# Cross attention in tiles of four heads by 32 keys, with four probability tiles added before the sum over keys

### What does this kernel compute?

```python
# B: 16 heads of 8, attn_mask over (query, key), key_padding_mask over (batch, key)
q = (query @ Wq.T + bq).reshape(B, Tq, H, DK)
k = (key @ Wk.T + bk).reshape(B, Tk, H, DK)      # Tk = 154
v = (value @ Wv.T + bv).reshape(B, Tk, H, DK)
scores = einsum('bqhd,bkhd->bhqk', q, k) / sqrt(DK)
scores = where(masked, -inf, scores)
attn = softmax(scores)
out = einsum('bhqk,bkhd->bqhd', attn, v) @ Wo.T + bo
# E: the same with a causal mask and a scale of 1/sqrt(Tk)
```

### What does the change do?

Each tile now holds 32 keys of each of the 4 heads, so that partition p of every tile belongs to head p // 32. DVE adds the `pt` of tiles 0 to 3 into `acc`, and PE multiplies `vmask` only with `acc` and with the `pt` of tile 4. To have the tiles in that order, `kbd` is written in another order, and the values, the transposed masks, the key columns and `vmask` are made in four quarters of 32 partitions each. The wrapped copies of the masks and of the context (`KW` and the second half of `ctxT`) are gone.

```diff
 pe_X_context
-            for j in range(NPER):
-                ins = matmul(o, flat[:, j * P % KP:j * P % KP + P], w[k + "_v"], ...)
+            for j in range(NPER):
+                for h in range(HG):
+                    ins = matmul(o[GR * h:GR * (h + 1), :], ctxT[:, GR * j:GR * (j + 1)], w[k + "_v"],
+                                 ..., tile_position=(0, GR * h))
 pe_X
-                                           kbd[rows, hp * 2 * KP:(hp + 1) * 2 * KP], ...
+                                           kbd_h[rows, 2 * hp:2 * hp + 2, :, :], ...
             def values(j):
-                sums = vmask[:, j, :]
-                for what in ((1, 0) if j == NPER - 1 else (0, 1)):
-                    for g in range(NG4):
-                        if what == (1 if j == NPER - 1 else 0):
-                            pe.wait_ge(s["exp"], ...)
-                        matmul(ps[cols, 6 + what, :], sums if what else vs[:, j, cols], pt{j % 2}{g}, ...)
+                for g in range(NG4):
+                    if j < NPER - 1:
+                        pe.wait_ge(s["exp"], both(k, b) * NPER * NG4 + NG4 * j + g + 1)
+                    matmul(ps[cols, 6, :], vs[:, j, cols], pt{j % 2}{g}, ...)
                 ins.then_inc(s["pv"], 1)
+            def sums():
+                for j in (0, NPER - 1):
+                    for g in range(NG4):
+                        pe.wait_ge(s["acc"], ...) if j == 0 else pe.wait_ge(s["exp"], ...)
+                        matmul(ps[GR * g:GR * (g + 1), 7, :], vmask[:, j, :], pt{j % 2}{g} if j else acc{g}, ...)
             for j in range(NPER):
                 if j + 1 < NPER:
                     keys(j + 1); shift(j + 1); hide(j + 1)
+                else:
+                    sums()
                 values(j)
 act_X
                 if j >= 2:
                     act.wait_ge(s["pv"], both(k, b) * NPER + j - 1)
+                    act.wait_ge(s["acc"], both(k, b) * NACC + NG4 * max(j - 3, 0) + g + 1)
 dve_X
+            for j in range(1, NPER - 1):
+                for g in range(NG4):
+                    dve.wait_ge(s["exp"], both(k, b) * NPER * NG4 + NG4 * j + g + 1)
+                    if j > 1:
+                        dve.wait_ge(s["acc"], both(k, b) * NACC + NG4 * (j - 2) + g + 1)
+                    nc.vector.tensor_tensor(acc{g}, pt{j % 2}{g}, acc{g} if j > 1 else pt0{g}, ALU.add)
             dve.wait_ge(s["pv"], both(k, b) * NPER + NPER)
 pe_masks (once)
-                    ins = matmul(ps[:, 2 + j, i * P:(i + 1) * P], amask[:, i, at:at + P], identb[:, :], ...)
+                    for h in range(HG):
+                        ins = matmul(ps[GR * h:GR * (h + 1), 2 + j, i * P:(i + 1) * P], amask[:, i, keys], identb[:, :], ...)
...
-                nc.tensor.matmul(o[:, 0:P], xmask[:, 0, at:at + P], ...); matmul(o[:, P:KP], xmask[:, 1, at:at + P], ...)
-                for b in range(B): matmul(ps[:, 1, 480 + ...], kmask[:, b, at:at + P], identb[:, 0:1], ...)
+                for h in range(HG):
+                    the same three, each into 32 partitions
 pool_X
-            nc.gpsimd.tensor_tensor(kbd as (h k), kt to (HG, KP), m4 to (HG, KP), ALU.mult)
+            nc.gpsimd.tensor_tensor(kbd_h as (h j k), kt to (HG, NPER, GR), m4 to (HG, NPER, GR), ALU.mult)
 pool_prepare
-            nc.gpsimd.tensor_copy(xmask[:, :, KP:KW], xmask_in[:, :, 0:KW - KP])
-                ins = nc.gpsimd.tensor_scalar(mask[:, :, KP:KW], given[:, :, 0:KW - KP], MASKED, None, ALU.mult)   # twice
 load_ctx: one transfer of the context in place of two; vmask: eight small transfers in place of one
```

More of the change, by code:

```diff
@@ L23 @@
 GR = P // NG4
-KW = 256
+KW = KP
 MASKED = -1e30
@@ L163, in decoder @@
         tmp = sb("tmp", [P, S])
-        ctxT = sb("ctxT", [P, 2, KP])
+        ctxT = sb("ctxT", [P, KP])
         onehot = sb("onehot", [P, NT, P])
@@ L176, in decoder @@
         amaskT = rot[:, 0:3, :].rearrange("p a n -> p (a n)")[:, 0:NPER * S // 2].bitcast(BF16).rearrange("p (j q) -> p j q", q=S)
-        ARENA = 11296
+        ARENA = 12000
         arena = sb("arena", [P, ARENA])
@@ L215, in decoder @@
         XA["B"] = XA["E"] = {n: sem(f"s_x_{n}") for n in (
-                "kv", "kt", "vrep", "kbd", "vs", "qp", "qt", "mask", "sc", "top", "mt", "mT", "mTc", "st", "exp", "pv", "o")}
+                "kv", "kt", "vrep", "kbd", "vs", "qp", "qt", "mask", "sc", "top", "mt", "mT", "mTc", "st", "exp", "acc", "pv", "o")}
         NXH = 2 * NT
+        NACC = (NPER - 2) * NG4
         used[0] = 0
@@ L229, in decoder @@
         kbd = TX["kbd"]
+        kbd_h = kbd.rearrange("p (j h k) -> p h j k", j=NPER, h=HG)
         vs = TX["vs"].rearrange("p (c n) -> p c n", c=NPER)
@@ L238, in decoder @@
         assert used[0] <= X_END
+        used[0] = X_END + NT * P
+        TX.update(**{f"acc{g}": cut(S) for g in range(NG4)})
+        assert used[0] <= ARENA - E1 * P
         used[0] = X_END + NT * P
@@ L435, in pe_X_context @@
             s = XA[k]
-            pe.wait_ge(SH[DH[k][0]]["ctx"], b * 32 + 32)
-            flat = ctxT[:, :, :].rearrange("p a n -> p (a n)")
-            nc.tensor.matmul(ps[:, XBANK[k], 0:KP], w[k + "_k"], flat[:, 0:KP], start=True, stop=True).then_inc(s["kv"], 1)
+            pe.wait_ge(SH[DH[k][0]]["ctx"], b * 16 + 16)
+            nc.tensor.matmul(ps[:, XBANK[k], 0:KP], w[k + "_k"], ctxT[:, :], start=True, stop=True).then_inc(s["kv"], 1)
             for j in range(NPER):
                 o = ps[:, XBANK[k] + 1 + j // 4, (j % 4) * P:(j % 4 + 1) * P]
-                ins = nc.tensor.matmul(o, flat[:, j * P % KP:j * P % KP + P], w[k + "_v"], start=True, stop=True)
+                for h in range(HG):
+                    ins = nc.tensor.matmul(o[GR * h:GR * (h + 1), :], ctxT[:, GR * j:GR * (j + 1)], w[k + "_v"],
+                                           start=True, stop=True, tile_position=(0, GR * h))
             ins.then_inc(s["kv"], 1)
@@ L462, in scores @@
                     ins = nc.tensor.matmul(ps[:, bank + g, 0:2 * KP], q_t[rows, i * P:(i + 1) * P],
-                                           kbd[rows, hp * 2 * KP:(hp + 1) * 2 * KP], start=True, stop=k0 == KS,
+                                           kbd_h[rows, 2 * hp:2 * hp + 2, :, :], start=True, stop=k0 == KS,
                                            skip_group_check=True, tile_position=(GR * g, 0))
@@ L498, in values @@
             def values(j):
-                sums = vmask[:, j, :]
-                for what in ((1, 0) if j == NPER - 1 else (0, 1)):
+                for g in range(NG4):
+                    if j < NPER - 1:
+                        pe.wait_ge(s["exp"], both(k, b) * NPER * NG4 + NG4 * j + g + 1)
+                    cols = slice(GR * g, GR * (g + 1))
+                    ins = nc.tensor.matmul(ps[cols, 6, :], vs[:, j, cols], TX[f"pt{j % 2}{g}"],
+                                           start=(j == 0), stop=(j == NPER - 1), skip_group_check=True,
+                                           tile_position=(0, GR * g))
+                ins.then_inc(s["pv"], 1)
+            def sums():
+                for j in (0, NPER - 1):
                     for g in range(NG4):
-                        if what == (1 if j == NPER - 1 else 0):
+                        if j == 0:
+                            pe.wait_ge(s["acc"], both(k, b) * NACC + NACC - NG4 + g + 1)
+                        else:
                             pe.wait_ge(s["exp"], both(k, b) * NPER * NG4 + NG4 * j + g + 1)
[L504 to L508, removed]
+                        nc.tensor.matmul(ps[GR * g:GR * (g + 1), 7, :], vmask[:, j, :],
+                                         TX[f"pt{j % 2}{g}"] if j else TX[f"acc{g}"], start=(j == 0), stop=(j == NPER - 1),
+                                         skip_group_check=True, tile_position=(0, GR * g))
             for n in range(NXH):
@@ L600, in dve_X @@
                 dve_G_pick(dve, ch, b - 1)
+            for j in range(1, NPER - 1):
[3 more added lines that the diff above has]
+                        dve.wait_ge(s["acc"], both(k, b) * NACC + NG4 * (j - 2) + g + 1)
+                    nc.vector.tensor_tensor(TX[f"acc{g}"], TX[f"pt{j % 2}{g}"], TX[f"acc{g}" if j > 1 else f"pt0{g}"], ALU.add)\
+                        .then_inc(s["acc"], 1)
             dve.wait_ge(s["pv"], both(k, b) * NPER + NPER)
@@ L623, in pool_X @@
             pool.wait_ge(s["kt"], both(k, b) + 1)
-            nc.gpsimd.tensor_tensor(kbd.rearrange("p (h k) -> p h k", h=HG), TX["kt"].unsqueeze(1).to_broadcast([P, HG, KP]),
-                                    m4.unsqueeze(2).to_broadcast([P, HG, KP]), ALU.mult).then_inc(s["kbd"], 1)
+            nc.gpsimd.tensor_tensor(kbd_h, TX["kt"].rearrange("p (j k) -> p j k", j=NPER).unsqueeze(1).to_broadcast([P, HG, NPER, GR]),
+                                    m4.unsqueeze(2).unsqueeze(3).to_broadcast([P, HG, NPER, GR]), ALU.mult).then_inc(s["kbd"], 1)
             pool.wait_ge(s["vrep"], both(k, b) + 1)
@@ L680, in pe_masks @@
             for j in range(NPER):
```

(36 more changed lines are left out.)

### What does the profiler show before the change?

The page is one execution under the profiler, slowest core; times in us unless marked ns, Lnnn a source line. Parts: engine busy times, 40 slices in busy tenths (PEclk is TensorE's granted clock), DMA queues, the critical chain, the costliest instruction groups (busy, mean ns, idle before and its releaser), DMA issues.

```text
span 1642.9 us, 43728 instructions
## 1 busy us (share of the span) xinstructions
PE 1404.0 (85%) x17627; PEld 873.3 (53%) x17639; DVE 954.7 (58%) x2511; ACT 759.9 (46%) x1942; POOL 240.2 (15%) x219
## 2 busy tenths in 40 slices
PE   5888888696499999999958999898989998899855
PEld 3343443393267666766643467445644565346545
DVE  4364644323477776877733676656764776567632
ACT  1313132251266665766622277225734474337534
POOL 3011210123030030110001200021001200030035
PEclk9989999798699999999978999898998999999968
DMA  9600000023230100100022000000000000000021
GB/s 330 234 17 1 18 1 7 17 61 97 77 144 4 25 21 10 36 4 17 4 57 68 1 2 1 5 13 2 2 5 11 4 1 1 1 14 2 2 89 52
DMA packets 57655, 59.72 MB, mean 36 GB/s; under 512 B 27869, under 2 KB 43104, under 8 KB 56304
## 3 DMA queue, kind: packets, MB, share of 16 engines
q1 hardware_dynamic: 54640, 51.63, 10.0%
q0 software_dynamic: 2528, 5.27, 1.0%
q10 hardware_dynamic: 288, 0.03, 0.0%
HBM read 33.22 MB, written 24.14 MB: 35 GB/s over the span
## 4 chain that ended last, share of the span: by engine, by line
PE 72%; DVE 14%; issue 4%; ACT 3%; DMA 2%; SPq 2%; POOL 2%; ACTq 0%; POOLq 0%; DVEq 0%
PE ps L1136 7%; PE ps L1524 6%; PE ps L1543 5%; PE ps L259 5%; PE ps L505 5%; PE ps L1557 4%; PE ps L1116 4%; PE ps L1126 4%; DVE arena L592 4%; PE ps L1157 4%; PE ps L1512 3%; PE ps L479 3%; PE ps L1171 2%; PE ps L1566 2%; PE ps L807 2%
## 5 line engine op out<-in xcount | busy, mean ns | idle before, releaser
L1269 DVE TENSOR_REDUCE nmax<-ps 128x1 f32<-128x512 f32 x256 | 166.7, 683 | 57.9 <-PE ps L1126 57.3
L1599 ACT ACTIVATE arena<-ps,arena 128x512 f32<-128x512 f32 (+3 forms) x256 | 135.3, 531 | 117.4 <-DVE arena L1662 109.1
L1662 DVE TENSOR_REDUCE arena<-ps 128x1 f32<-128x512 f32 (+3 forms) x256 | 124.3, 487 | 76.5 <-PE ps L1528 74.8
L1229 ACT ACTIVATE arena<-ps,nmax 128x512 f32<-128x512 f32 x172 | 119.0, 692 | 82.4 <-DVE nmax L1269 81.2
L1543 PE MATMUL ps<-sqc,arena 128*128 128x128 f32 x640 | 108.6, 292 | 20.0 <-DVE arena L1670 19.8
L1277 DVE COPY arena<-ps 128x512 f32<-128x512 f32 x128 | 88.0, 687 | 37.8 <-PE ps L1136 36.2
L592 DVE TENSOR_REDUCE arena<-ps 128x8 f32<-128x1232 f32 x64 | 88.9, 1437 | 30.1 <-PE ps L467 30.1
L1670 DVE TENSOR_SCALAR arena<-arena 128x512 f32<-128x512 f32 (+3 forms) x256 | 100.8, 394 | 9.1
L259 PE MATMUL ps<-identb 128*128 128x512 bf16 x366 | 104.8, 450 | 1.4 <-DVE kcol L713 1.4
L1524 PE MATMUL ps<-arena 64*128 64x384 f32 (+3 forms) x512 | 106.0, 493 | 0.0
L604 DVE RECIPROCAL arena<-ps 128x128 f32<-128x128 f32 x8 | 7.7, 958 | 160.7 <-PE ps L505 160.7
(11 more groups left out here) (357 smaller groups left out, 2658.9 us busy)
## 6 DMA issues: line engine op xcount, KB each, us to landing
xs_d<-onehot SPq DMA_DIRECT2D x4, 2560.0 KB, 23.9
cw<-in_cw SPq DMA_DIRECT2D x2, 2048.0 KB, 13.0
rv<-in_rv SPq DMA_DIRECT2D x2, 1536.0 KB, 19.4
late<-in_gw SPq DMA_DIRECT2D x3, 1024.0 KB, 10.9
arena<-gs_d SPq DMA_DIRECT2D x23, 129.0 KB, 2.1
onehot<-q_s SPq DMA_DIRECT2D x96, 8.0 KB
arena<-xs_d SPq DMA_DIRECT2D x23, 64.0 KB, 1.8
xs_d<-arena SPq DMA_DIRECT2D x23, 64.0 KB, 1.6
```

Of the source, the lines that this page charges most:

```text
L1229: nc.scalar.activation(PB[k % 6], ps[:, k % 5, :], ACT.Exp, bias=nmax[:, u:u + 1], accum_out=rsum[:, b % 2, u:u + 1]).then_inc(SD["exp"], 1)
L1269: nc.vector.tensor_reduce(nmax[:, k % NU:k % NU + 1], ps[:, k % 5, :], AX.X, ALU.max, negate=True)\
L1599: nc.scalar.activation(TF["p%d" % (n % 2)][:, h * S:h * S + wd], ps[:, FSB[n % 2][h], 0:wd], ACT.Exp, bias=TF["nmax"][:, k4:k4 + 1], accum ...
L1662: nc.vector.tensor_reduce(TF["nmax"][:, k4:k4 + 1], ps[:, FSB[n % 2][h], 0:wd], AX.X, ALU.max, negate=True)\
```

### What were the times without the change?

| what | value |
|---|---|
| time, median of 3 | 1642.51 us |
| the profiled execution's own time | 1644.7 us |
| its span | 1642.9 us |
| PE busy | 1404.0 us (85%) |
| DVE busy | 954.7 us (58%) |
| ACT busy | 759.9 us (46%) |
| POOL busy | 240.2 us (15%) |
| share of PE in the chain that ended last | 72% |
| of that, PE at L505 / L479 | 5% / 2% |
| DVE at L592 in the chain | 4% |

### What did the forecast say?

The prediction took PE to bound the loop over key tiles. From 1642.5 us it took 23.3 us for shorter steps and added 6 us for projections and 8 us for masks: about 1633 us, between 1624 and 1642 us.

### Did it help?

The edit hardly moved the run time (-0.48%).

The kernel with the change takes 1637.59 us (median of 17 runs, 1631.72 to 1644.59); the kernel before, run beside it, 1644.76 us. The ratio is 0.9952, with a 95% interval of 0.9941 to 0.9964: 7.9 us less, between 5.9 and 9.7. The prediction said 1633 us, 9.5 us less, in a range that holds the time. That the sum came out near is partly luck: one of its terms was six times too large, and two losses, a round trip between PE and ACT and a lower granted clock, were not in it.

What follows compares the result with a forecast made beforehand.

Steps and rivals of the forecast that it cites:

- PE as the bound, three steps shorter per pass: Key-tile loop: dropping three of five vmask groups shortens three steps by 0.97 us each, 23.3 us less over 8 passes.
- A step of E at 2.55 us: Second cross attention's key-tile loop: a step falls from 3.52 us to 2.55 us, still over ACT's 2.42 us.
- The additions on DVE as free: Twelve additions a pass on idle DVE, 2.4 to 2.7 us per four, end before PE finishes tile 3's values; counted nothing.
- The narrow matmuls at 14 us: Values' projections and mask preparation: many added narrow matmuls at 0.068 us each cost 6 us plus 8 us.
- 6 us for the values' projections: Values' projection goes from 10 to 40 matmuls, 1.5 us more in each of 8 passes, about half hidden.
- 8 us for the masks: Masks, made once before the first pass, go from 20 to 80 and 35 to 125 matmuls: 8 us more.
- its slow case: Narrow matmuls at 0.12 us each: projections add 29 us, masks 16 us, ending about 1664 us; slower by over 0.2%: 0.10.

### Why was the prediction right in its range, and which terms were wrong?

Main cause. PE sets the pace in both cross attentions, and three of five groups of matmuls with the ones matrix were taken off it in each of 8 passes (one pass for each of 4 batches in each attention). The profiles show a pass of the first cross attention (B) at 19.16 us in place of 21.72 us, 2.56 us less, with no time at half clock in either. A pass of the second (E) takes 18.95 us in place of 20.85 us, 1.90 us less, with 5 us at half clock in both. With the new tiles but all five groups of sums a pass of B stays at 21.72 us and the kernel at 0.9992 of before, so it is the sums that made the passes shorter. That is 4 x 2.56 + 4 x 1.90 = 17.8 us, of which 7.9 us arrived.

The largest part of the rest is a lower granted clock: its mean is 0.9196 with the change and 0.9254 before, and within the kernels 0.01 of clock goes with 10.5 us, which makes 6.1 us. The mask stage in front of the first pass took 2.4 us more in the profiles (7.64 us in place of 5.29 us), though the timed runs of the new tiles alone show no such loss (1.3 us less, interval 4.6 less to 2.0 more). Together 17.8 - 2.4 - 6.1 = 9.3 us, inside the measured 5.9 to 9.7 us. This account is good to a few us only. About 0.0008 of the lower clock is arithmetic, as 18 us at full clock are gone from the mean. Without that part the sum is 10.2 us, and without the mask stage also it is 12.6 us, so that 1 to 5 us of the loss have no proven owner.

- PE as the bound, three steps shorter per pass. Right, and seen in every profile. The size was 23.3 us, at 0.97 us a step. In B the step went from 4.11 to 3.25 us, 0.86 us less, since the values group ahead of a change of tile shape takes 1.00 us and not 0.89 us.
- A step of E at 2.55 us. Wrong: it takes 2.95 us. The forecast compared PE's sum with ACT's 2.42 us and left out that the scores rotate over six banks, so that PE waits for the second exponential of the step before. With a seventh bank the step took 2.67 us and the inner waits were gone. This and the 0.11 us took 5.5 us from the 23.3 us.
- The additions on DVE as free. Right, within the 3 us that the runs can tell. With the additions beside five sums the kernel took 1.0010 of before, without them 0.9992, and a pass of B 21.75 us beside 21.72 us; with 8 of 12 additions left out the change kept its time (0.9967 beside 0.9961) and its clock (0.9187 beside 0.9196). A group of four additions took 2.50 us, inside the 2.4 to 2.7 us of the forecast.
- The narrow matmuls at 14 us: 6 us for the values' projections, 8 us for the masks. This is the step that failed most. It priced them in a row, at 0.068 us each, from matmuls of 64 columns. (At that price the 90 more of the second mask part would be 6.1 us and not about 5 us, and in its slow case, at 0.12 us each, the masks would be 18 us more and not 16 us.) Four matmuls on 32 columns each run beside one another: 40 records took 2.36 us where 10 full ones took 2.34 us, and 80 took 2.32 us where 20 did. The Trainium skill, "TensorEngine Tiling (Array Packing)", Key Properties, states that different tiles can load weights and multiply in parallel; the trace agrees. Only the second mask part grew, by about 2.2 us. With the new tiles alone the kernel took 0.9992 of before (0.9972 to 1.0012). The forecast had the counter-evidence in hand: the eight records of a vmask group in the kernel before, 0.59 us each, held PE for 0.97 us together.
- The clock. Not in the forecast at all. Behind each pass PE is half idle while DVE takes reciprocals, and then the granted clock falls from 2.4 to 1.2 GHz: behind the second pass of B, from the first reciprocal to the fall, PE was busy for 2.00 of 3.87 us in the kernel before and for 1.50 of 2.87 us in the kernel after. With the change the falls came longer, 6.9 us in place of 3.4 us in that place, and 12.2 us in place of none in the last pass of E. The same places show in two separate profiles of the change. A kernel that also left out 8 of the 12 additions has the second place and not the first. Which pass of E holds how much differs between the three profiles of kernels with five sums, so the four passes are better taken together: 29 us at half clock in each of the three profiles with two sums, and 14 to 22 us in those with five. Over all runs the two kernels with two sums and six banks ran at 0.919 to 0.920, those with five sums at 0.923 to 0.926, with or without additions. Ten dummy matmuls in each pass, added to the change where PE waits for the reciprocals, raised the clock from 0.9196 to 0.9325 and lowered the time from 0.9961 to 0.9848 of before. The Trainium skill, "TensorE: Matmul & The Clock Gate", What's actually happening, puts it that "the default state is throttled, and activity releases the throttle"; that agrees with the dummy matmuls.

So the forecast of 9.5 us less and the measured 7.9 us agree because a cost of 14 us that was at most 2.4 us made room for 5.5 us of gain that never was and for about 6 us of clock. What stays open is why the shorter passes meet longer falls of the clock: the kernel with seven banks has shorter passes still and a clock of 0.9275, so it is not that less work on PE always means less clock.

### What carries over to other kernels?

Price narrow matmuls at different column positions by groups that run side by side, not one by one. When a bound falls, look for the next one also in the round trip through the buffers between two engines, not only in each engine's busy time. And compare the mean granted clock of both kernels over many runs before explaining a difference of half a per cent: here 0.006 of clock was worth about 6 us beside a net gain of 7.9 us.

### What did the runs show of the hardware?

- Ten dummy matmuls in PE's waits behind each pass, about 2.1 us of work a pass, took the kernel with the change from 0.9961 to 0.9848 of before. Its mean granted clock went from 0.9196 to 0.9325.
- 80 bf16 matmuls of 128x128 on 32 columns took the 2.32 us of 20 on 128 columns, both at half clock.
- With seven banks between PE and ACT in place of six a step of E took 2.67 us in place of 2.95 us.
- The kernel with the change ran between 1631.5 and 1642.4 us in 12 runs and between 1631.7 and 1644.6 us in 17 others, and its mean granted clock alone carried most of that: correlations of -0.79 and -0.87.
